# A recurrent block in a new order on all engines, and the first layer norm of the last stage moved behind its first projections

### What does this kernel compute?

```python
x = x + rwkv(_layernorm(x))     # two norms in a row, then the norm `pre`
x = x + ffn(_layernorm(x))      # butterfly weights, gelu between
x = x + causal_attention(_layernorm(x))
x = six_layers(x)               # windowed attention, then gated ffn, 6 times

# rwkv, time mixing
xk, xv, xr = xn * mix + shift(xn) * (1 - mix)     # one mix for each
k = exp(min(xk @ Wk, 60)); v = xv @ Wv; r = xr @ Wr
wk, wkv = scan over the tokens with decay, of k and of k * v
x = x + (sigmoid(r) * wkv / (wk + eps)) @ Wo
# rwkv, channel mixing
x = x + sigmoid(xr @ Cr) + silu(xk @ Ck) @ Cv

# ffn: 9 butterfly stages mix the 512 hidden units in pairs, before and after gelu
h = butterfly(x @ W_exp + b_exp, up_weights)
h = gelu(h + up_bias)
y = butterfly(h, down_weights) @ W_con + b_con + down_bias
```

### Which lines change?

All lists of `rwkv_ffn` get a new order. The norms come ahead of the first UP stages; two DOWN stages (0 and 1) come early; UP 2 and 3 lie inside the loop over the chunks, UP 6 to 8 behind it. The last products of each block (`add_out`, `add_down`) are interleaved with other work. `up_bias`, `identb` and `down_bias` are computed at other places, the load of the Silu table and the tanh of `sig` change places, and the numbers of `keep_busy` products differ. In `layers`, the norm of the second half moves behind the first projections on all engines; one memset (of `x0`) moves to the end of `causal`, two (of `val`) move to GpSimd, and TensorE waits for them only at the first `mix`.

```diff
+                if k == DOWN and n == 2:
+                    pe.wait_ge(lowed, HCH)
...
+            def project(c, j):
+
+                bank, read = ((k_ps, lowed), (v_ps, kv_done), (r_ps, gated))[j]
+                if c == 0:
+                    pe.wait_ge(blended, j + 1)
+                    if j == 1:
+                        pe.wait_ge(xa_out, 1)
+                else:
+                    pe.wait_ge(read, c)
+                pe.matmul(bank[:], w_kvr[:, j, c * P:(c + 1) * P], mixed_in[:, j, :],
+                          start=True, stop=True).then_inc(kvr, 1)
+
+            def add_out(c):
+
+                pe.wait_ge(out_done, c + 1)
+                mm = pe.matmul(o_ps[:], w_o[:, c, :], out_c[:, c, :], start=(c == 0), stop=(c == HCH - 1))
+                if c == HCH - 1:
+                    mm.then_inc(o_done, 1)
+
...
             up_chunks = [0]
             pe.wait_ge(ident_in, 16)
-            for n in range(3):
-                partners(UP, n)
-
             pe.wait_ge(xa_tok, 1)
             for t in range(TILES):
                 turn = pe.transpose(v_ps[:, t * P:(t + 1) * P], z3[:, t, :], shared.ident[:])
             turn.then_inc(z_turned, 1)
+            partners(UP, 0)
+            lns.turn_back(pe, 2)
+            partners(UP, 1)
+            pe.wait_ge(kvr_in, 16)
+            project(0, 0)
+            project(0, 1)
+            project(0, 2)
+            project(1, 0)
+            keep_busy(1)
+            project(1, 1)
+            project(1, 2)
+            project(2, 0)
+            partners(UP, 2)
+            keep_busy(3)
+            project(2, 1)
+            keep_busy(4)
+            project(2, 2)
+            project(3, 0)
+            project(3, 1)
+            partners(DOWN, 2)
             partners(UP, 3)
-            lns.turn_back(pe, 2)
+            pe.wait_ge(wo_in, 16)
+            add_out(0)
+            add_out(1)
+            project(3, 2)
+            keep_busy(4)
             partners(UP, 4)
-
-            pe.wait_ge(kvr_in, 16)
-            pe.wait_ge(xa_out, 1)
-            project(0)
+            add_out(2)
+            keep_busy(1)
             partners(UP, 5)
-            project(1)
-            partners(UP, 6)
-            project(2)
-            project(3)
-
-            pe.wait_ge(wo_in, 16)
-            for c in range(HCH):
-                keep_busy((0, 2, 5, 1)[c])
-                pe.wait_ge(out_done, c + 1)
-                mm = pe.matmul(o_ps[:], w_o[:, c, :], out_c[:, c, :], start=(c == 0), stop=(c == HCH - 1))
-            mm.then_inc(o_done, 1)
+            add_out(3)
+            partners(DOWN, 3)
             pe.wait_ge(xb_done, 1)
             lnf.turn_in(pe, 0, xb)
-            partners(DOWN, 2)
-            keep_busy(2)
+            partners(UP, 6)
+            partners(DOWN, 4)
+            keep_busy(1)
             lnf.turn_back(pe, 0)
-            turn_up()
-            partners(DOWN, 3)
-            keep_busy(1)
-
+            partners(DOWN, 5)
             pe.wait_ge(cm_in, 16 * 3)
+            pe.wait_ge(blended_c, 1)
+            up(0, c_k, mixed_c[:, 0, :])
             pe.wait_ge(blended_c, 2)
             pe.matmul(tok_ps[:], c_r[:], mixed_c[:, 1, :], start=True, stop=True).then_inc(cr_done, 1)
-            up(0, c_k, mixed_c[:, 0, :])
             up(1, c_k, mixed_c[:, 0, :])
-            partners(DOWN, 4)
+            add_down(0, c_v, 0)
             up(2, c_k, mixed_c[:, 0, :])
+            add_down(0, c_v, 1)
             up(3, c_k, mixed_c[:, 0, :])
-            for c in range(HCH):
-                if c == 2:
-                    partners(DOWN, 5)
-                pe.wait_ge(hid_done, c + 1)
-                mm = pe.matmul(y_ps[:], c_v[:, c, :], hid[:, c, :], start=(c == 0), stop=(c == HCH - 1))
-            mm.then_inc(y_done, 1)
+            add_down(0, c_v, 2)
+            add_down(0, c_v, 3)
             partners(DOWN, 6)
-
             pe.wait_ge(xd_done, 1)
             pe.wait_ge(sig_done, 1)
             lnf.turn_in(pe, 1, xd)
-            keep_busy(2)
+            turn_up()
             partners(DOWN, 7)
+            keep_busy(1)
+            partners(DOWN, 8)
             lnf.turn_back(pe, 1)
             pe.wait_ge(up_out, 1)
             pe.wait_ge(xnf_out, 1)
             up(0, shared.w_up, xnf[:])
             up(1, shared.w_up, xnf[:])
-            partners(DOWN, 8)
+            pe.wait_ge(fly_steps[DOWN], HCH * STAGES)
+            add_down(1, shared.w_down, 0)
             up(2, shared.w_up, xnf[:])
+            add_down(1, shared.w_down, 1)
             up(3, shared.w_up, xnf[:])
-            pe.wait_ge(fly_steps[DOWN], HCH * STAGES)
-            for c in range(HCH):
-                pe.wait_ge(hid_done, HCH + c + 1)
-                mm = pe.matmul(y_ps[:], shared.w_down[:, c, :], hid[:, c, :], start=(c == 0), stop=(c == HCH - 1))
-            mm.then_inc(y_done, 1)
+            add_down(1, shared.w_down, 2)
+            add_down(1, shared.w_down, 3)
...
-            for n in range(3):
-                same(UP, n)
+            same(DOWN, 0)
+            same(UP, 0)
             act.wait_ge(z_turned, 1)
             act.copy(xa[:], v_ps[:]).then_inc(xa_out, 1)
-            same(UP, 3)
+            same(DOWN, 1)
             act.wait_ge(firsts_zero, 4)
             act.wait_ge(rest_done, 1)
             act.wait_ge(lns.back, 1)
-            spread(lns.feat, 0, xn, late, 0, xn_out, late_out)
-            same(UP, 4)
+            spread(lns.feat, 0, xn, xn_out)
+            shift(xn, late, 0, 0, xn_out, late_out)
+            shift(xn, late, 1, 0, xn_out, late_out)
+            shift(xn, late, 2, 0, xn_out, late_out)
+            same(UP, 1)
             exp_keys(0)
-            same(UP, 5)
+            same(DOWN, 2)
+            same(UP, 2)
             act.wait_ge(const_set, 2)
             own_keys(0)
+            exp_keys(1)
             tanh_gates(0)
-            exp_keys(1)
             own_keys(1)
+            exp_keys(2)
+            same(UP, 3)
             tanh_gates(1)
-            exp_keys(2)
             own_keys(2)
             tanh_gates(2)
-            same(UP, 6)
             exp_keys(3)
             own_keys(3)
             tanh_gates(3)
-            same(DOWN, 0)
+            same(UP, 4)
+            same(UP, 5)
+            same(DOWN, 3)
+            same(UP, 6)
+            switch_to(ACT.Silu, 1)
+            same(DOWN, 4)
+            act.wait_ge(lnf.back, 1)
+            spread(lnf.feat, 2, xn_c, xn_c_out)
+            shift(xn_c, late_c, 0, 3, xn_c_out, late_c_out)
+            shift(xn_c, late_c, 1, 3, xn_c_out, late_c_out)
             same(UP, 7)
-            same(DOWN, 1)
+            act.wait_ge(up_done, 1)
+            act.activation(hid[:, 0, :], up_ps[0][:], ACT.Silu).then_inc(hid_done, 1)
+            same(DOWN, 5)
+            act.wait_ge(up_done, 2)
+            act.activation(hid[:, 1, :], up_ps[1][:], ACT.Silu).then_inc(hid_done, 1)
             same(UP, 8)
-            same(DOWN, 2)
-            act.wait_ge(lnf.back, 1)
-            spread(lnf.feat, 2, xn_c, late_c, 3, xn_c_out, late_c_out)
-            same(DOWN, 3)
             act.wait_ge(cr_done, 1)
             act.activation(sig[:], tok_ps[:], ACT.Tanh, scale=0.5).then_inc(sig_done, 1)
-            switch_to(ACT.Silu, 1)
-            for c in range(HCH):
-                if c == 2:
-                    same(DOWN, 4)
-                act.wait_ge(up_done, c + 1)
-                act.activation(hid[:, c, :], up_ps[c % 2][:], ACT.Silu).then_inc(hid_done, 1)
-            switch_to(ACT.Gelu, 2)
-            same(DOWN, 5)
+            act.wait_ge(up_done, 3)
+            act.activation(hid[:, 2, :], up_ps[0][:], ACT.Silu).then_inc(hid_done, 1)
+            act.wait_ge(up_done, 4)
+            act.activation(hid[:, 3, :], up_ps[1][:], ACT.Silu).then_inc(hid_done, 1)
+            same(DOWN, 6)
+            same(DOWN, 7)
             act.wait_ge(up_turned, 1)
             act.copy(shared.w_up[:], o_ps[:]).then_inc(up_out, 1)
-            same(DOWN, 6)
+            switch_to(ACT.Gelu, 2)
+            same(DOWN, 8)
...
             lns.statistics(dve, 0, rows)
-            dve.wait_ge(ident_in, 16)
-            dve.tensor_copy(shared.identb[:], shared.ident[:]).then_inc(ident_b, 1)
             lns.normalise(dve, 0, rows, z1)
             dve.wait_ge(lns.hat_done, TILES)
             lns.statistics(dve, 1, z1)
             dve.wait_ge(vec_in, 16)
-            dve.tensor_scalar(rest[:], vec[:, C_MIX:C_MIX + 5], -1.0, 1.0, ALU.mult, ALU.add).then_inc(rest_done, 1)
-            stage(UP, 0)
+            dve.tensor_tensor(shared.down_bias[:], vec[:, C_CON:C_CON + 1], vec[:, C_DOWN_BIAS:C_DOWN_BIAS + 1], ALU.add).then_inc(biases, 1)
             lns.normalise(dve, 1, z1, z2)
             dve.wait_ge(lns.hat_done, 2 * TILES)
             dve.wait_ge(gb_in, 16)
             dve.tensor_tensor(z1[:], z2[:], row_gb[:, 0:1, :].to_broadcast([P, TILES, P]), ALU.mult).then_inc(scaled, 1)
             dve.wait_ge(scaled, 1)
```

(176 more changed lines are left out.)

### What does the profiler show before the change?

One profiled execution on the slowest core, in us unless ns is written; L12 is line 12 of the kernel. 1 busy time (PEld: TensorE's weight loads), 2 busy tenths in 40 slices (PEclk: granted clock), 3 DMA queues, 4 the chain that ended last, 5 costly groups with the idle time before them and its releaser, 6 DMA issues. The chain is left out here.

```text
span 686.7 us, 22269 instructions; the slowest of 8 cores (673.2 to 686.7 us)
## 1 busy us (share of the span) xinstructions
PE 599.7 (87%) x8506; PEld 387.3 (56%) x8506; DVE 529.1 (77%) x1145; ACT 420.6 (61%) x903; POOL 419.6 (61%) x335
## 2 busy tenths in 40 slices
PE   1786787999996769999999899899989998999875
PEld 0432233675654236767575666576756665666664
DVE  2799644778884767898988697888989898889832
ACT  1552465888884346676766476666676666667641
POOL 1013100133131699889899788998998799888901
PEclk9999799999999779999999999999999999999987
DMA  8930002000000211315141424242423433222300
GB/s 196 314 121 1 0 0 85 3 1 2 2 0 1 54 45 52 78 50 168 51 130 41 144 63 126 64 144 74 113 78 89 130 76 114 57 72 51 83 4 9
DMA packets 24296, 49.59 MB, mean 72 GB/s; under 512 B 4800, under 2 KB 8640, under 8 KB 23296
## 3 DMA queue, kind: packets, MB, share of 16 engines
q1 hardware_dynamic: 23232, 47.11, 24.0%
q10 hardware_dynamic: 960, 1.06, 0.6%
HBM read 22.85 MB, written 0.26 MB: 34 GB/s over the span
## 5 line engine op out<-in xcount | busy, mean ns | idle before, releaser
L2027 POOL TENSOR_TENSOR lay_rn<-lay_n2c,all_minus_half 128x16 f32<-128x16 f32 x48 | 139.7, 2910 | 23.0 <-DVE lay_n2c L1835 21.8
L2036 POOL TENSOR_TENSOR lay_qka<-lay_qkc,lay_qks 128x512 f32<-128x512 f32 x96 | 121.1, 1273 | 23.3 <-DVE lay_qks L1819 23.2
L1385 PE MATMUL lay_b<-all_w_qkv,all_x 128*128 128x512 f32 x192 | 100.0, 634 | 9.5 <-DVE lay_val L1961 3.8
L2047 POOL TENSOR_TENSOR all_w_heads<-lay_qka,lay_rn 128x512 f32<-128x512 f32 x96 | 98.6, 1047 | 0.0
L1654 ACT ACTIVATE lay_sq<-lay_b 128x512 f32<-128x512 f32 x96 | 57.6, 602 | 34.0 <-DVE lay_qks L1819 30.7
L1819 DVE TENSOR_TENSOR lay_qkc<-lay_b,tab_cos 128x512 f32<-128x512 f32 x96 | 65.7, 684 | 8.0 <-POOL lay_qka L2036 3.7
L1438 PE MATMUL lay_b<-all_ident,all_w_heads 128*128 128x128 f32 x384 | 54.8, 283 | 17.5 <-POOL all_w_heads L2047 17.5
L1438 PEld LDWEIGHTS lay_b<-all_ident,all_w_heads 128*128 128x128 f32 x384 | 46.8, 146 | 35.5 <-POOL all_w_heads L2047 24.3
L1819 DVE TENSOR_TENSOR lay_qks<-lay_b,tab_sin 128x512 f32<-128x512 f32 x96 | 65.4, 681 | 0.0
L1829 DVE TENSOR_REDUCE lay_n<-lay_sq 128x16 f32<-128x1024 f32 x48 | 57.9, 1206 | 8.9 <-ACT lay_sq L1654 8.6
L1202 POOL TENSOR_TENSOR cau_probs<-cau_probs,cau_rtotal 128x128 f32<-128x128 f32 (+1 forms) x32 | 18.9, 612 | 70.2 <-DVE cau_rtotal L1140 70.2
(11 more groups left out here) (225 smaller groups left out, 1276.3 us busy)
## 6 DMA issues: line engine op xcount, KB each, us to landing
lay_val<-lay_v_tok SPq DMA_DIRECT2D x144, 128.0 KB, 2.4
all_w_qkv<-w_qkv SPq DMA_DIRECT2D x6, 1536.0 KB, 6.9
lay_val<-lay_v_tok SPq DMA_DIRECT2D x94, 64.0 KB, 2.0
all_w_o<-w_o SPq DMA_DIRECT2D x6, 512.0 KB, 4.4
all_w_heads<-w_heads SPq DMA_DIRECT2D x1, 2048.0 KB, 12.2
all_w<-w SPq DMA_DIRECT2D x6, 341.0 KB, 4.1
all_w<-w SPq DMA_DIRECT2D x6, 192.0 KB, 4.7
rwkv_w_kvr<-w_kvr SPq DMA_DIRECT2D x1, 768.0 KB, 14.5
```

The source lines that it names most:

```text
L1385: pe.matmul(ps[PROJ[w][m % 2][j]][:], x0[:, at:at + P], w_qkv[:, l % 2, c0:c0 + BANK], start=True, stop=True).then_inc(proj[w][j], 1)
L2027: pool.tensor_tensor(rn[:, m % 2, w, :], n2c[:, m % 2, w, :], shared.minus_half[:, 0:HEADS], ALU.pow).then_inc(rnorm[w], 1)
L2036: pool.tensor_tensor(cut(qka[:, w, :], j), cut(qkc[:, w, :], j), cut(qks[:, w, :], j), ALU.add).then_inc(rotated[w][j], 1)
L2047: pool.tensor_tensor(heads(qkr[:, m % 2, w, :])[:, :, j * HALF:(j + 1) * HALF], cut(qka[:, w, :], j), rn[:, m % 2, w, :].unsqueeze(2).to_b ...
```

### What were the times without the change?

| what | before |
|---|---|
| median of 3 runs, us | 685.5 (681.97 to 686.09) |
| the profiled execution's own time, us | 688.52 |
| its span on the slowest core, us | 686.7 |
| spans of the 8 cores, us | 673.2 to 686.7 |
| busy: PE, DVE, ACT, POOL | 87%, 77%, 61%, 61% |
| first stage begins to write its result `all_xs` at, us | 111.66 |
| first projection of the layers begins at, us | 224.29 |

### What did the forecast say?

No engine was taken to be full in the first stage; the token chain and the butterfly steps in its way bound it. Gains of 6 + 7 + 3 = 16 us take 685.5 to 669.5 us, range 662 to 679.

### Faster or slower?

The kernel now needs 2.4% less time.

The changed kernel takes 668.75 us, the median of 4 executions, against 685.01 us for the kernel before on the same chip: a ratio of 0.9764, with a 95% interval of 0.9730 to 0.9797, or 16.3 us less. In the profiled execution (669.13 us) the eight cores span 662.3 to 666.2 us, 663.5 in the mean; before it was 679.3 in the mean, so 15.8 us less, and the cores lie closer together.

What follows compares the result with a forecast made beforehand.

Steps and rivals of the forecast that it cites:

- the chain of the tokens, held up by butterfly steps: First stage: tokens, norm, blend, scan, projection, norm, delayed by butterfly steps in in-order lists, bound it; savings reach the end.
- 6 us ahead of xb: First stage up to xb: with the norms first, xb was to come at 66 instead of 71.97 us.
- The loop starts 9 us earlier, and about 6 of them stay, as two stages come into it: Chunk loop: start near 28 instead of 36.88 us; two stages inside and three behind leave about 6 us.
- 7 us from xb to the result: First stage behind xb: fewer butterfly steps, early Silu table and interleaved last products take 7 off 39.7 us.
- 3 us at the start of the layers: Layers' start: projection at 220.1 instead of 224.3 without the memset wait; norm work returns later, 3 us net.
- The way to the other side: In-order lists: norm steps wait for butterfly stages at some fifteen places, about 1.3 us each, giving 689 us.
- the sum of 16: Whole kernel: the three gains, 6 + 7 + 3 us, taken off 685.5 us to give 669.5.

### Why was the prediction right?

It forecast 669.5 us, within 662 to 679, and the time is 668.75. The main cause of the 16.3 us is that waits in the in-order lists are gone, not work: VectorE's work in the first stage is the same 73 us, now in 98 us instead of 112. In the mean over the cores at a mean granted clock of at least 0.955, the first stage's new order alone took 9.7 us off a core's span and the layers' new start alone 4.9, and 14.6 is nearly all of the 15.1 us by which that mean fell from the kernel before to the changed one.

**That the chain of the tokens, held up by butterfly steps, sets the end of the first stage: right.** The stage became 10.6 us shorter in the mean, the causal stage behind it took 0.4 more, and the gain reached the end.

**6 us ahead of xb, the sum behind the time mixing: 4.7 in the mean, 7.9 on the core whose rows it used.** For the earlier start of the chunk loop it named the norms alone, and they carry only half of it. With the norms first and six UP stages still ahead of the chunk loop the kernel was slower by 4.7 us: the blend came 6 us earlier, but the loop 2.5 us later, since each stage follows the last by 2.5 to 3.4 us though VectorE works 1.13. With two stages moved into the loop and the norms left in place nothing was gained either, 4.1 us at the loop's start being lost in the loop. The whole order, norms first and two UP stages ahead of the loop instead of six, brings it 8.7 us forward; four stages moved without the norms was not run.

**"The loop starts 9 us earlier, and about 6 of them stay, as two stages come into it": the mechanism right, the loss too small in the mean.** The loop gave back 3.7 of 8.7 us. The two stages are 2.1 of them; the other 1.6 is the lengthening of two scans beside GpSimd that is shown below and was not foreseen. Of the start's gain 4.7 stayed at xb; on core 3, whose rows were used, 7.9 of 11.0, a loss of 3 as forecast.

**7 us from xb to the result: 5.9 in the mean, 5.5 on core 3.** The reasons were sized too freely. The Silu table loaded early and the first product moved, alone, shortened this stretch by 1.0 us; the transpose behind xb taken ahead, alone, by nothing; both with the clock kept by 1.9. The other 4 us are left to the rest of the new order, which was only read from the timelines of core 4, before and after: from xb to the norm's end 5.65 us instead of 6.55, with one stage instead of two ahead of the normalise; from there to ScalarE's read of the transposes 0.74 instead of 2.53; from the first blend's end to the first Silu 1.28 where it was 3.30 from the last blend's. What the interleaved last products bring was not run alone and stays open.

**3 us at the start of the layers: 4.9. This is the step that was mis-sized most.** It took 4.2 us for the first projection, which no longer waits for a memset, and gave 1.2 back for the norm's work, which returns later. The 4.2 came true: from the last write of the causal stage to the first projection it took 4.94 us before and 0.74 after. The 1.2 did not: from the first projection to the first scores it took 22.6 us in the mean before and 22.2 after, with the norm's work in it. One thing that was left out works that way: the wait had also cost the clock. The six first products took 5.10 us on core 3 (4.4 to 5.1 over the cores) at a granted clock of 0.50 before, and 2.81 at 1.00 after. But full clock alone did not shorten the stretch: with only the memsets taken out of the way and the norm still first, the products took 2.74 us and the stretch 22.7. The mean span was 4.5 us shorter all the same, so the memsets are most of the 4.9.

**The way to the other side**, norm steps that wait for stages put ahead of them, was real where single parts were moved (a 2.62 us wait with two stages in the loop, 2.38 behind the transpose), but in the whole order it did not show: the result of the first stage came 10.6 us earlier.

So the sum of 16 came so close partly by luck, from terms that erred both ways: 6 + 7 + 3 against 4.7 + 5.9 + 4.9. The rows were those of the slowest core, whose first-stage result came at 111.7 us where the mean was 107.5.

### What carries over to other kernels?

A side chain that one interleaves with the main one costs its latency from step to step (here about 3 us), not its busy time (1.13 us), wherever the main chain has to wait for several of its steps in a row; spread the steps one by one over the main chain's length, on all engines at once. Moving a single operation in one list mostly moves the wait to the next item of another list. A wait of TensorE behind which its clock has fallen also slows the products that follow (here 5.10 us instead of 2.81), but read what reaches the end behind them: on that core the stretch to the first scores became only 0.8 us shorter (22.94 to 22.19), with the norm's work moved into it.

### What did the runs show of the hardware?

GpSimd and VectorE held each other up. Timelines of GpSimd and VectorE on core 3 of the changed kernel:

```profile
42.78 1.27 POOL L749 TENSOR_TENSOR rwkv_numer<-rwkv_wkv,rwkv_gate 128x512 f32<-128x512 f32 x1 [10.09 <-ACT rwkv_gate L497]
43.36 1.78 DVE L628 TENSOR_TENSOR_SCAN rwkv_sk<-rwkv_timed,rwkv_key 128x512 f32<-128x512 f32 x1
44.02 2.17 POOL L754 TENSOR_TENSOR rwkv_out_c<-rwkv_numer,rwkv_inverse 128x512 f32<-128x512 f32 x1
45.06 2.21 DVE L630 TENSOR_TENSOR_SCAN rwkv_skv<-rwkv_timed,rwkv_kv 128x512 f32<-128x512 f32 x1
```

On each of the eight cores the third chunk's two scans took about 1.8 and 2.2 us; the other six took 1.2. GpSimd's product took 2.17, its others 1.27. The ends fit turns, not sharing: the first scan ends 1.1 us behind the end of GpSimd's first product (44.05), the second product 1.05 us behind the end of that scan (45.14), and the second scan 1.1 us behind the end of that product (46.19). In the kernel before GpSimd worked beside the reciprocal, which has one input in SBUF, and there neither was longer. Its last product met DOWN 0 instead, whose inputs both lie in SBUF. Core 3 of the kernel before:

```profile
68.15 1.27 POOL L701 TENSOR_TENSOR rwkv_out_c<-rwkv_numer,rwkv_inverse 128x512 f32<-128x512 f32 x1 [0.79 <-DVE rwkv_inverse L611]
68.87 1.49 DVE L565 SCALAR_TENSOR_TENSOR rwkv_dn_x<-rwkv_dn_x,rwkv_fly_w,rwkv_dn_same 128x128 f32<-128x128 f32 x4
```

DOWN 0 took 1.48 to 1.50 us on all eight cores there, and 1.14 in the changed kernel, where it stands at 15 to 18 us and no product of 512 columns runs on GpSimd. The Trainium skill, page "SBUF — State Buffer", section "SBUF: two separate sides", calls the port pair between the two engines "an exclusive lock, not a bandwidth split", for a VectorE operation with two SBUF inputs against a GpSimd one that reads SBUF; this trace agrees, with about 0.6 and 1.0 us for the two scans. It came about since the new order puts two things ahead of the second gate's tanh on ScalarE: the exponential of the third chunk's keys, which began only at 39.67 us, and UP 3's copy (1.26 us). GpSimd's product, which waited for that gate, slipped from beside a reciprocal to beside the scans. That is read from the timelines; no run puts the tanh back.
